# Modulation-row sums and the second block's norms of a fused TTT and mixture-of-experts kernel, reordered

### What is the reference?

```python
mod = (_silu(c) @ wmod).reshape(4, 6, 1, -1)
sa, ca, ga, sb, cb, gb = (mod[:, i] for i in range(6))
ga, gb = sign(ga) * maximum(abs(ga), 0.25), sign(gb) * maximum(abs(gb), 0.25)
h = layernorm(x) * (1 + ca) + sa
# per row t of a sequence, with K, V, Q = h @ theta_K.T, ...:
#   g = 2/1024 * (W @ k + b - v); W -= 0.01 * outer(g, k); b -= 0.01 * g; y = W @ q + b
x = x + ga * y
h = layernorm(x) * (1 + cb) + sb
# softmax router, top 2 of 8 experts, gated MLPs of 1024, and a shared one of 2048
x = x + gb * (shared(h) + routed(h))
```

### What was edited?

On role 0 the tiles 5 to 7 are loaded early into `cb_bc`, `sb_bc` and `tmpo`, and the norms of tiles 4 to 7 move into the queries of the first block. The `ga` sums begin there too. GpSimd sums `cb` by itself, with loads on its own queue in `rowstg2`; VectorE sums `sb` between the updates of unit 0, with loads in the upper half of `rowstg[1]`. ScalarE sums no rows any more. The four clearing transfers stand at four places. On role 1 each of the four rows is summed in one even unit (0, 2, 4, 6). The first weights of the experts' phase (`w0g`) are asked for at a step of their own.

```diff
@@ -91,22 +91,24 @@
...
             out += ([("n", 1, et + 3)] if et < 4 else []) + [("q", 0, et)]
-        out += [("v", 0, 1, i) for i in range(4)] + [("qg", 0), ("qg", 1)]
+            if 2 <= et < 6:
+                out += norm_of(et + 2)
+            elif et >= 6:
+                out += [("row", et - 6)]
+        out += [("v", 0, 1, i) for i in range(4)] + [("row", 2), ("row", 3), ("qg", 0), ("qg", 1)]
     else:
...
 
-        out += [("kw1", 0, 0), ("g", 0, 0), ("kw1", 0, 1), ("row", 0), ("row", 1), ("sc", 0), ("row", 2), ("qw", 0, 0)]
-        out += [("g", 0, 1), ("row", 3), ("qw", 0, 1)] + update(0, 0) + [("row", 4)] + update(0, 1) + [("row", 5), ("xe",)]
-        out += update(0, 2) + [("row", 6), ("b", 0)] + update(0, 3) + [("row", 7), ("bc", 2, 0), ("bc", 2, 1), ("o", 0, 0)]
-        out += update(0, 4) + [("row", 8), ("o", 0, 1)] + update(0, 5) + [("row", 9), ("row", 10)]
-        out += update(0, 6) + [("row", 11)] + update(0, 7) + norm_of(4) + [("row", 12)]
-        out += [("v", 1, 0, 0), ("kw", 1, 0), ("kw", 1, 1)] + norm_of(5) + [("row", 13), ("v", 1, 0, 1), ("kw", 1, 2)]
-        out += [("kw", 1, 3), ("row", 14)] + norm_of(6) + [("v", 1, 0, 2), ("kw", 1, 4), ("row", 15), ("v", 1, 0, 3)]
-        out += norm_of(7) + [("kw", 1, 5), ("row", 16)] + [("v", 1, 1, i) for i in range(4)] + [("row", 17)]
-        out += [("kw", 1, 6), ("kw", 1, 7), ("row", 18)] + [("zero", i) for i in range(4)]
+        out += [("kw1", 0, 0), ("g", 0, 0), ("kw1", 0, 1), ("row", 4), ("row", 5), ("xe",), ("sc", 0), ("qw", 0, 0)]
+        out += [("row", 6), ("row", 7), ("g", 0, 1), ("qw", 0, 1), ("bc", 2, 0), ("bc", 2, 1)] + update(0, 0) + [("o", 0, 0)]
+        out += update(0, 1) + [("row", 16), ("v", 1, 0, 0), ("o", 0, 1)] + update(0, 2) + [("row", 17), ("v", 1, 0, 1)]
+        out += [("kw", 1, 0), ("b", 0)] + update(0, 3) + [("zero", 0), ("row", 18), ("v", 1, 0, 2), ("kw", 1, 1)]
+        out += update(0, 4) + [("row", 19), ("v", 1, 0, 3), ("kw", 1, 2)] + update(0, 5) + [("row", 20), ("v", 1, 1, 0)]
+        out += [("kw", 1, 3)] + update(0, 6) + [("row", 21), ("v", 1, 1, 1), ("kw", 1, 4)] + update(0, 7) + [("zero", 1)]
+        out += [("row", 22), ("v", 1, 1, 2), ("kw", 1, 5), ("v", 1, 1, 3), ("row", 23), ("kw", 1, 6), ("kw", 1, 7)]
 
...
@@ -173,14 +175,11 @@
...
                 fill[(1, 2, 5, 7)[i] if first else (1, 2, 4, 7)[i]] += [("qs", 4 * (s - 4) + i)]
-        if NPRE and s in (2, 4, 6):
-            row = {2: 4, 4: 3, 6: 2}[s]
+        if NPRE and s in (0, 2, 4, 6):
+            row = {0: 4, 2: 3, 4: 2, 6: 5}[s]
             for dt in range(DT):
                 (grad[1] if dt < 2 else fill[dt - 1]).append(("mr", row, dt))
-        if NPRE and s in (3, 5, 7):
-            for i in range(3 if s < 7 else 2):
-                fill[(2, 4, 6)[i]] += [("mr", 5, 3 * (s // 2 - 1) + i)]
-        for row, at, dt in ((4, 3, 3), (3, 5, 3), (2, 7, 5), (5, 8, 0)):
+        for row, at, dt in ((4, 2, 5), (3, 4, 5), (2, 6, 5), (5, 8, 0)):
             if NPRE and s == at:
...
@@ -189,9 +188,9 @@
...
 
-            out += [("kw1", 1, 0), ("g", 1, 0), ("row", 19), ("kw1", 1, 1), ("sc", 1), ("row", 20), ("qw", 1, 0)]
-            out += [("row", 21)] + [("k", 1, et) for et in range(4)] + [("row", 22)] + [("k", 1, et) for et in range(4, DT)]
-            out += [("row", 23), ("g", 1, 1), ("qw", 1, 1)] + [("bc", row, jh) for row in (4, 3) for jh in range(2)]
+            out += [("kw1", 1, 0), ("g", 1, 0), ("kw1", 1, 1), ("sc", 1), ("qw", 1, 0)] + [("k", 1, et) for et in range(4)]
+            out += [("zero", 2)] + [("k", 1, et) for et in range(4, DT)] + [("zero", 3), ("g", 1, 1), ("qw", 1, 1)]
+            out += [("bc", row, jh) for row in (3, 4) for jh in range(2)]
             for g in range(2):
...
@@ -524,15 +522,21 @@
...
 
+        def beside(g, NPRE):
+
+            return not NPRE and 5 <= g < 8
+
         def x_place(g, NPRE=0):
...
                 return ((x2b, 0), (x2b, D), (tmpo, 0))[g - 1]
+            if beside(g, NPRE):
+                return ((cb_bc, 0), (sb_bc, 0), (tmpo, 0))[g - 5]
             return ((xb, 0), (rowstg2, D))[x_slot(g, NPRE)]
...
 
-            return sum(x_slot(i, NPRE) == x_slot(g, NPRE) for i in (0, *range(4, g + 1)) if i <= g)
+            return sum(x_slot(i, NPRE) == x_slot(g, NPRE) for i in (0, *range(4, g + 1)) if i <= g and not beside(i, NPRE))
 
...
@@ -662,11 +666,9 @@
...
                 t, i = (x2b, rowstg2)[n % 4 // 2], n % 2
-                if 8 <= n < 12:
-                    t, i = rowstg[1], n - 8
-                elif 12 <= n < 18:
-                    t, i = ((rowstg2, 0), (rowstg2, 1), (rowstg[1], 3))[n % 3]
-                elif n >= 18:
+                if n >= 16:
+                    t, i = rowstg[1], 2 + n % 2
+                elif n >= 8:
                     t = rowstg2
...
@@ -729,10 +731,10 @@
...
                             t.wait_ge(v_mod, 2 * DT + MOD_ROWS.index((row, DT - 1)) + 1)
-                        elif row in (2, 5):
-                            t.wait_ge(v_mod, 3 * DT if row == 2 else 5 * DT)
+                        elif row == 4:
+                            t.wait_ge(g_row, DT)
                         else:
-                            t.wait_ge(g_row, DT if row == 4 else 2 * DT)
+                            t.wait_ge(v_mod, {2: 3, 3: 4, 5: 6}[row] * DT)
                         free_bank(t, step)
...
@@ -1090,12 +1092,8 @@
...
                         after(s_, "p_x", "x", g)
-                        if g == 4 and not NPRE:
-                            s_.wait_ge(g_row, 2)
                         s_.copy(ap(hft[(g // 4) % 2], (g % 4) * P, [[DT * 512, P], [512, DT], [1, P]]),
                                 ap(At[BANK[step, 0]], 0, [[1024, P], [P, DT], [1, P]])).then_inc(S["a_x"], 1)
-                        if 4 <= g < 8 and not NPRE:
-                            s_.dma_start(xb[:, :], x_rows(g + 1)).then_inc(ld_x[0], 16)
                     elif kind == "cols":
...
@@ -1109,12 +1107,6 @@
...
                                           AF.Identity, scale=-1.0).then_inc(S["a_vr"], 1)
-                    elif kind == "row" and arg[0] >= DT:
-                        n = arg[0]
-                        dt, acc = n % DT, (cb_bc, sb_bc)[n // DT - 1]
-                        s_.wait_ge(ld_row[n % 4], 16 * (n // 4 + 1))
-                        s_.activation(acc[:, :] if dt == 0 else row_stage(n), row_stage(n), AF.Identity,
-                                      scale=silc[:, dt:dt + 1]).then_inc(a_row, 1)
                     elif kind == "w0":
...
@@ -1124,8 +1116,8 @@
...
                         lo, n = block_cols(j, kind)
-                        if kind == "k" and j == 1 and not NPRE and et % 4 == 0:
-                            s_.wait_ge(g_row, 10 if et else 3)
+                        if kind == "k" and (j, et) == (1, 0) and not NPRE:
+                            s_.wait_ge(v_mod, 4 * DT)
                         if kind == "q" and (j, et) == (NPRE // 4, 0):
...
@@ -1285,14 +1279,15 @@
...
                                                    op0=ALU.mult, op1=ALU.add).then_inc(v_mod, 1)
-                    elif kind == "row" and arg[0] < DT:
-                        dt = arg[0]
-                        v.wait_ge(ld_row[dt % 4], 16 * (dt // 4 + 1))
+                    elif kind == "row":
+                        n, dt = arg[0], arg[0] % DT
+                        acc = sb_bc if n >= 16 else ga_bc
+                        v.wait_ge(*((ld_row[n % 2], 16 * (n // 2 - 5)) if n >= 16 else (ld_row[n % 4], 16 * (n // 4 + 1))))
                         if dt == 0:
-                            v.tensor_scalar_mul(ga_bc[:, :], row_stage(dt), silc[:, 0:1]).then_inc(v_mod, 1)
+                            v.tensor_scalar_mul(acc[:, :], row_stage(n), silc[:, 0:1]).then_inc(v_mod, 1)
                         else:
-                            v.wait_ge(v_mod, 2 * DT + dt)
-                            v.scalar_tensor_tensor(ga_bc[:, :], row_stage(dt), silc[:, dt:dt + 1], ga_bc[:, :],
+                            v.wait_ge(v_mod, (3 * DT if n >= 16 else 2 * DT) + dt)
+                            v.scalar_tensor_tensor(acc[:, :], row_stage(n), silc[:, dt:dt + 1], acc[:, :],
                                                    op0=ALU.mult, op1=ALU.add).then_inc(v_mod, 1)
...
@@ -1708,6 +1703,30 @@
...
 
+                def load_sum(n):
+
+                    g.dma_start(row_stage(n), ap(d_wmod, (n - DT) * P * 6 * D + 4 * D, [[6 * D, P], [1, D]])).then_inc(ld_sum, 16)
+
+                if not NPRE:
+
+                    g.wait_ge(a_c, 1)
+                    g.wait_ge(v_mod, 3 * DT)
+                    after(g, "v_xn", "xn", 5)
+                    load_sum(DT)
+                    for n in range(DT, 2 * DT):
+                        w, dt = row_stage(n), n - DT
+                        g.wait_ge(ld_sum, 16 * (dt + 1))
+                        if dt:
+                            g.wait_ge(g_row, dt)
+                        if n + 1 < 2 * DT:
```

(79 more changed lines are left out.)

### Where does the old version spend its time?

The page is one execution under the profiler, slowest core; times in us unless marked ns, Lnnn a source line. Parts: engine busy times, 40 slices in busy tenths (PEclk is TensorE's granted clock), DMA queues, the critical chain, the costliest instruction groups (busy, mean ns, idle before and its releaser), DMA issues.

```text
span 1524.3 us, 22664 instructions; the slowest of 8 cores (1491.4 to 1524.3 us)
## 1 busy us (share of the span) xinstructions
PE 1366.2 (90%) x8108; PEld 751.5 (49%) x8207; DVE 677.1 (44%) x1158; ACT 405.4 (27%) x640; POOL 164.1 (11%) x151
## 2 busy tenths in 40 slices
PE   1788366899999998898999999999999999999997
PEld 1443122444554554454444666666666666444453
DVE  5434502756656648654333522222222222236775
ACT  2134322435435444334111212221221121110110
POOL 0100322101101001061100000000000000012230
PEclk9889787899999999899999999999999999999999
DMA  8953367322223125395973679989999996467762
GB/s 228 226 175 138 111 169 233 119 74 97 76 77 98 49 70 160 111 243 117 220 180 104 170 183 200 199 152 207 214 170 170 218 191 116 101 247 258 245 207 112
DMA packets 94950, 245.23 MB, mean 161 GB/s; under 512 B 8166, under 2 KB 16486, under 8 KB 93544
## 3 DMA queue, kind: packets, MB, share of 16 engines
q0 software_dynamic: 44640, 102.26, 35.1%
q1 hardware_dynamic: 41858, 115.89, 22.4%
q10 hardware_dynamic: 8326, 25.45, 5.5%
HBM read 249.88 MB, written 73.40 MB: 212 GB/s over the span
## 4 chain that ended last, share of the span: by engine, by line
PE 77%; DVE 8%; DMA 7%; issue 4%; ACT 2%; ACTq 1%; POOL 0%; DVEq 0%; SPq 0%; POOLq 0%
PE u L1029 11%; PE up L1003 9%; PE gate L1003 9%; PE up L995 7%; PE gate L995 7%; PE prep L762 7%; PE prep L1029 6%; PE u L927 3%; DMA rowstg<-wmod 2%; PE up L833 2%; PE up L892 2%; PE gate L892 2%; PE up L859 2%; PE gate L849 2%; DMA Wbf<-thK 1%
## 5 line engine op out<-in xcount | busy, mean ns | idle before, releaser
L1570 DVE TENSOR_TENSOR act<-up,sgb 128x640 bf16<-128x640 f32 x64 | 52.8, 824 | 224.1 <-PE up L1003 224.1
L1199 ACT ACTIVATE sgb<-gate 128x512 bf16<-128x512 f32 (+1 forms) x80 | 44.2, 554 | 293.1 <-PE gate L995 284.1
L1567 DVE TENSOR_TENSOR act<-up,sgb 128x512 bf16<-128x512 f32 (+1 forms) x80 | 50.8, 637 | 140.4 <-PE up L995 127.9
L1201 ACT ACTIVATE sgb<-gate 128x640 bf16<-128x640 f32 x64 | 45.1, 704 | 249.7 <-PE gate L1003 249.7
L1029 PE MATMUL u<-w0d,act 128*128 128x512 bf16 x393 | 91.7, 379 | 0.8
L1029 PE MATMUL u<-w1d,act 128*128 128x512 bf16 x396 | 91.8, 379 | 0.6
L1443 DVE TENSOR_TENSOR WT<-WT,u 128x512 f32<-128x512 f32 x128 | 81.8, 678 | 19.5 <-PE u L927 19.5
L927 PE MATMUL u<-Gsb,Ktk 128*128 128x512 bf16 x232 | 70.2, 405 | 19.5 <-DVE WT L1443 17.7
L1769 POOL DMA_INDIRECT hx<-h2m,sl x36 | 39.5, 1097 | 402.1 <-DVE sl L1550 393.8
L762 PE MATMUL prep<-hft,s_thK 128*128 128x512 bf16 (+1 forms) x264 | 59.4, 372 | 25.7 <-ACT Kft L1135 21.5
L1003 PE MATMUL up<-hfe,w1u 128*128 128x320 bf16 x512 | 74.8, 299 | 0.0
(11 more groups left out here) (270 smaller groups left out, 2258.1 us busy)
## 6 DMA issues: line engine op xcount, KB each, us to landing
yx<-ring SPq DMA_DIRECT2D x40, 512.0 KB, 8.3
rowstg<-wmod SPq DMA_DIRECT2D x20, 512.0 KB, 5.2
hx<-zero ACTq DMA_DIRECT2D x4, 2560.0 KB
hxb<-hx ACTq DMA_DIRECT2D x8, 1280.0 KB, 21.9
x2b<-x SPq DMA_DIRECT2D x18, 512.0 KB, 4.1
x2s<-x2b SPq DMA_DIRECT2D x18, 512.0 KB, 5.5
ring<-x2s SPq DMA_DIRECT2D x18, 512.0 KB, 8.9
x2s<-ring SPq DMA_DIRECT2D x18, 512.0 KB, 9.0
```

Source lines behind the costliest of these rows:

```text
L1199: s_.activation(sgb[n % 2][:, 0:COLS[k]], R[n % 2][:, 0:COLS[k]], AF.Silu).then_inc(a_g2, 1)
L1201: s_.activation(ap(sgb[n % 2], 0, [[ACW, P], [HC, 2], [1, HC]]), ap(gate2, 0, [[1024, P], [512, 2], [1, HC]]), AF.Silu).then_inc(a_g2, 1)
L1567: v.tensor_mul(act[k % 2][:, fj * ACW:fj * ACW + COLS[k]], R[2 + n % 2][:, 0:COLS[k]], sgb[n % 2][:, 0:COLS[k]]).then_inc(v_act, 1)
L1570: v.tensor_mul(ap(act[k % 2], fj * ACW, [[DT * ACW, P], [HC, 2], [1, HC]]), ap(up2, 0, [[1024, P], [512, 2], [1, HC]]), ap(sgb[n % 2], 0, ...
```

### What were the times without the change?

| what | value |
|---|---|
| time, median of 3 | 1529.08 us |
| profiled execution, its own time | 1525.85 us |
| span of the slowest core in it (core 2, role 0) | 1524.3 us |
| TensorE busy on core 2 | 1366.2 us (90%) |
| VectorE, ScalarE, GpSimd busy on core 2 | 677.1, 405.4, 164.1 us |
| DMA on core 2 | 245.23 MB, mean 161 GB/s |

### What was predicted before the run?

The even cores' losses before their steady part were taken to bound the kernel: 40.4 - 10.2 - 5 = 25 us off core 2's 1524.3 us gives near 1499 us, plus 4.8 us median over span, about 1504 us, range 1492 to 1520.

### Did it help?

The kernel now needs 1.4% less time.

With the change the kernel took 1506.52, 1507.42 and 1512.88 us, against 1527.98 to 1533.69 us before: a ratio of 0.9861 with a 95% interval of 0.9813 to 0.9909, faster by 1.4%. Runs in which one die was slowed are left out of all numbers here.

What follows compares the result with a forecast made beforehand.

Steps and rivals of the forecast that it cites:

- what sets the time: Even cores set the end (core 2 1524.3 us, slowest odd 1498.1 us), so only about 26 us of gain can show.
- the waits removed: At the second block's start, TensorE's waits for normalised tiles (20.5 us) and first key (19.9 us), 40.4 us, should mostly go.
- the norms among the queries: Four norms now stand between the first block's queries; an estimated 5 us of waiting there was allowed.
- the sums on VectorE: VectorE sums eight rows of the third sum between state updates, 1.27 us each; all 10.2 us counted as cost.
- The feared way to slower: Clears beside row loads: three waits like the 19.9 us one cost 60 us against 40.4, about 1549 us; slower chance 0.05.

### Why was the prediction right, and where it was wrong?

**The main cause.** The even cores lost their time where the second block begins, and the change took two things from that path: the late rows of two modulation sums, and the norms of that block. Either is worth about half. With the clearing transfers together at their old place and the norms put back, so that the sums' new engines were left, the even cores took 1514.0 us; with the sums' engines put back instead, so that the early norms were left, they took 1514.3 us. The kernel before took 1525.6 us in the same session, so either gave 11 to 12 us. With both parts, and the clears at the old place, they took 1503.5 us, against 1522.9 us in that session, 19.4 us. Each of these kernels keeps the small rest of the change (the earlier first sum, the earlier places of the late rows, the regrouped sums of the odd cores), which was not tried by itself; the 3.5 us by which the two parts exceed the whole may be that rest, counted twice, or a price that they share.

**Right: what sets the time.** The prediction said that the even cores set the end, that only some 26 us could show before the odd ones do, and that the even ones would come level with them. The odd cores stayed at 1493.0 us in the mean (1494.3 in the profile of before), so their regrouped sums were neutral. The even ones fell to 1504.0 us, still 11 us above them, and so still set the time.

**Right in direction, low in size: the waits removed.** It took off 40.4 us, TensorE's waits for tiles (20.5 us) and for the block's first key (19.9 us), and put back 10.2 us for the sums that VectorE took over, 30.2 us net. In the stretch from the first block's last value to the first broadcast of a late row, with those sums in it, TensorE's idle time on core 2 fell by 34.0 us, from 53.9 to 19.9. The stretch itself fell by 45.4 us, from 139.7 to 94.3 us. The other 11.4 us are busy time, which the prediction did not count: the transposes of the four norms had left the stretch (3.7 us before), and its granted clock was 0.89 in place of 0.79.

**Mis-sized: the norms among the queries.** 5 us of waiting were allowed for the four norms between the first block's queries. That stretch grew by 16.2 us, from 20.1 to 36.4 us. On ScalarE the logarithm of a tile stood behind the eviction of the query ahead of it, and TensorE waited for each tile (9.7 us in four waits). Behind the first three waits it worked mostly at the lower of its two clock levels (1.2 against 2.4 GHz; granted 0.60, 0.53 and 0.54 in these groups): eight query matmuls took 3.01 us in place of 1.73. The transposes that came here took 2.8 us more. With the statistics asked for one query ahead, an order on ScalarE alone, the stretch fell to 29.1 us and the even cores by 9.6 us to 1494.4 us. In core 2's profile the lead at the broadcast was 12.1 us, of which 4.0 us were an earlier first query, which that order does not explain; from the first query to the broadcast it was 8.2 us (122.4 against 130.6).

**Right size, other reason: the sums on VectorE.** The 10.2 us were counted as VectorE's time for eight more sums. They took 13.6 us of its time, but what stands on the chain is one load: a row issued just after the first clear took 13.16 us, against some 5 us with the clears together at the end. The Trainium skill, DMA: Bandwidth & Descriptors, section Issuing engines are not separate DMA queues, says that transfers started by different engines run on the same 16 DMA engines and interleave; the trace agrees, the clear being on ScalarE's queue and the row on SyncE's.

**Not counted: the clears moved on.** 5.0 us of the gain were lost at the first output tile, whose store took 10.22 us in place of 5.53, with three clears issued in the 39 us before it. With all four clears together, 34 to 37 us ahead of it, the row loads were quick, but that store took 15.15 us, and the even cores were level (1503.5 against 1504.0 us). The nearness of the last clear does not decide this alone: with the norms put back and the clears spread, the last two stood as far ahead of the store as in the changed kernel (14 and 21 us), the other two 82 us and more, and it took 5.45 us. That it waits for the clearing still under way fits these numbers; no run isolates it. The feared way to slower, three row loads that each hold the path up like the 19.9 us wait (1549 us in all), did not come: one stood on the chain.

So the sum, 40.4 - 10.2 - 5 = 25 us for core 2, came out at 45.4 - 16.2 - 5.0 = 24.2 us, the sums' cost being within the 45.4 us, and 22.4 us of it stood at the end. The total was right by luck in part: the idle time removed was near the forecast (34.0 against 30.2 us), but 11.4 us of busy time that nobody had counted offset the 11.2 us by which the queries were mis-sized.

### What carries over to other kernels?

What one part of a change is worth depends on the parts beside it: here each was worth about 11 us alone and 19 us together, but with the clears in the way of late loads one without the other was worth 2 to 5 us. Undo one and look, and then the other, and also move what may stand in the way, before either is credited. When work is moved into a gap of another engine, count the chain it needs there (here eviction, logarithm, exponential, normalisation, transposes), in the order of the queue that it joins, and not only its busy time. A bulk transfer should start where the next transfer that is waited for is far off.

### What did the runs show that was not expected?

VectorE's operations grew longer while GpSimd summed beside it. A sum step took 1.27 us before and 1.71 us in the mean now, and one took 3.11 us. The timeline of core 2 (start, length) shows that one:

```profile
171.01 2.35 POOL L1728 TENSOR_TENSOR cb_bc<-cb_bc,rowstg 128x1024 f32<-128x1024 f32 x1
...
171.34 3.11 DVE L1290 SCALAR_TENSOR_TENSOR sb_bc<-rowstg,silc,sb_bc 128x1024 f32<-128x1024 f32 x1
...
176.16 1.27 DVE L1290 SCALAR_TENSOR_TENSOR sb_bc<-rowstg,silc,sb_bc 128x1024 f32<-128x1024 f32 x1
```

It began within GpSimd's add and ended 1.09 us after that add's end (174.45 against 173.36), as if it had stood still until then. Two other operations of VectorE that began within an add (at 157.59 and 179.38 us) ended 1.08 and 1.07 us after its end. The Trainium skill, SBUF — State Buffer, section Who interferes with whom, describes this: VectorE and GpSimd share a pair of ports under an exclusive lock, and a VectorE instruction with two inputs in SBUF contends with a GpSimd instruction that reads SBUF. The trace agrees for the adds, with these three. For GpSimd's multiplies it does not: the sum step at 176.16 us began within one (174.56 to 177.41) and took 1.27 us, and another, at 202.23 us (within 202.15 to 205.00), took 2.11 us and ended before the multiply did. GpSimd's multiply by a column took longer than its add of two tiles, 2.92 against 2.50 us, and also with VectorE idle (2.87 us at 149.77 us).
